# The second bias of a quantized feed-forward block, rounded as 128 by 4 columns instead of as a row

### Which function is being tuned?

```python
def quant_bias_int32(b, s_in, s_w):
    s = s_in * s_w                       # s_w: one scale per output feature
    return jnp.round(b / s) * s

def quant_linear(x, w, b):
    xq, s_in = quant_act_uint8(x)        # s_in: one scale, from the maximum over all of x
    wq, s_w = quant_weight_int8_perchannel(w)
    return einsum('btd,fd->btf', xq, wq) + quant_bias_int32(b, s_in, s_w)

h = relu(quant_linear(layernorm(x), w1, b1))
x = x + quant_linear(h, w2, b2)
```

### What was edited?

The bias is loaded as 128 x 4 (feature c * 128 + p on partition p, column c) instead of as a row that is the same on every partition. After tile 3 of the first batch VectorE makes the column of output scales, rounds the bias on 128 x 4, and widens the result to 4 x 128 columns. After tile 9 of that batch TensorE turns it with four transposes into bank 5; VectorE scales the row of scales in one operation after tile 8 and copies the row of biases out of bank 5 after tile 15.

```diff
--- before.py
+++ after.py
@@ -239,7 +239,7 @@
         w8 = sb("w8", [P, 2, D], I8, x_nat_at + 2 * D * 4)
         wb = sb("wb", [P, 2, D], BF16, x_nat_at + 2 * D * 4 + 2 * D)
         at[0] = c_nat_at
-        s_w2_wide = sb("s_w2_wide", [P, KT, P], F32)
+        wide = sb("wide", [P, KT, P], F32)
         sc = sb("sc", [P, 8], F32)
         g_xmax, g_xall, s_in, inv_in, g_hmax, g_hall, s_h, inv_h = (sc[:, i:i + 1] for i in range(8))
         am1, s_w1, inv_w1 = (sb(n, [P, FT], F32) for n in ("am1", "s_w1", "inv_w1"))
@@ -248,7 +248,8 @@
         at[0] = group_at
         b2_row = sb("b2_row", [P, D], F32)
         scale2_row = sb("scale2_row", [P, D], F32)
-        rnd_a, rnd_b, rnd_c = (sb(n, [P, P], F32) for n in ("rnd_a", "rnd_b", "rnd_c"))
+        rnd_a, rnd_b, rnd_c = (sb(n, [P, FT], F32) for n in ("rnd_a", "rnd_b", "rnd_c"))
+        b2_c, scale2_c = (sb(n, [P, KT], F32) for n in ("b2_c", "scale2_c"))
         zero = sb("zero", [P, 1], F32)
         xq8 = sb("xq8", [P, TT, D], U8)
         xqb = sb("xqb", [P, TT, D], BF16)
@@ -483,9 +484,9 @@
             sp.wait_ge(scores_ready, B * UN // 2)
             for t in range(TT):
                 load_x1(0, t)
-            with nc.allow_non_contiguous_dma(reason="2048 biases, once"):
+            with nc.allow_non_contiguous_dma(reason="2560 biases, once"):
                 sp.dma_start(b1_c[:, :], b1.rearrange("(c p) -> p c", p=P)).then_inc(small2_in, 16)
-            sp.dma_start(b2_row[:, :], b2.partition_broadcast(P)).then_inc(small2_in, 16)
+                sp.dma_start(b2_c[:, :], b2.rearrange("(c p) -> p c", p=P)).then_inc(small2_in, 16)
             for t in range(1, TT):
                 store_x1(B - 1, t)
             for t in range(TT):
@@ -870,16 +871,20 @@
                 first_product(n)
 
             pe.wait_ge(w2_placed, W2_PARTS)
-            pe.wait_ge(wide_ready, 1)
-            for m in range(KT):
-                tr = pe.transpose(banks[:, 4, cut(m)], s_w2_wide[:, m, :], ident[:, :])
-            tr.then_inc(row_turned, 1)
+            def turn_row(i):
+
+                pe.wait_ge(wide_ready, i + 1)
+                for m in range(KT):
+                    tr = pe.transpose(banks[:, 4 + i, cut(m)], wide[:, m, :], ident[:, :])
+                tr.then_inc(row_turned, 1)
+
+            turn_row(0)
             pe.wait_ge(acc1_taken, B * FT)
 
 
             for k in range(B):
                 if k == 1:
-                    pe.wait_ge(rows_ready, D // P)
+                    pe.wait_ge(rows_ready, 2)
                 if k >= 2:
                     pe.wait_ge(scaled_ready, (k - 1) * TT)
                 for f in range(FT):
@@ -888,6 +893,8 @@
                         mm = pe.matmul(sum_bank(k, t), hq[:, (k * FT + f) % HQ, cut(t)], w2T[:, f, :],
                                        start=(f == 0), stop=(f == FT - 1))
                     mm.then_inc(hq_used, 1)
+                    if k == 0 and f == 9:
+                        turn_row(1)
 
 
         @block.scalar
@@ -1364,8 +1371,9 @@
 
             dve.memset(zero[:, :], 0.0).then_inc(zero_ready, 1)
             dve.wait_ge(zero_ready, 1)
-            def round_bias(dst, b_, s_, ra, rb, rc, ready=None):
-
+            def round_bias(dst, b_, s_, n):
+
+                ra, rb, rc = rnd_a[:, 0:n], rnd_b[:, 0:n], rnd_c[:, 0:n]
                 big, magic = float(1 << 22), 1.5 * float(1 << 23)
                 link(dve.reciprocal(ra, s_))
                 link(dve.tensor_tensor(ra, b_, ra, ALU.mult))
@@ -1374,20 +1382,16 @@
                 link(dve.tensor_scalar(rc, rb, magic, None, ALU.add))
                 link(dve.tensor_scalar(rc, rc, magic, None, ALU.subtract))
                 link(dve.tensor_tensor(ra, ra, rc, ALU.add))
-                last = dve.tensor_tensor(dst, ra, s_, ALU.mult)
-                if ready is None:
-                    link(last)
-                else:
-                    last.then_inc(ready, 1)
+                link(dve.tensor_tensor(dst, ra, s_, ALU.mult))
 
             for n in range(B):
                 first_product(n)
                 if n == KT:
-                    dve.tensor_copy(s_w2_wide[:, :, :], s_w2[:, :].unsqueeze(2).to_broadcast([P, KT, P])
+                    dve.tensor_copy(wide[:, :, :], s_w2[:, :].unsqueeze(2).to_broadcast([P, KT, P])
                                     ).then_inc(wide_ready, 1)
                     link(dve.tensor_scalar(s1[:, :], s_w1[:, :], s_in, None, ALU.mult))
                     dve.wait_ge(small2_in, 32)
-                    round_bias(b1q[:, :], b1_c[:, :], s1[:, :], rnd_a[:, 0:FT], rnd_b[:, 0:FT], rnd_c[:, 0:FT])
+                    round_bias(b1q[:, :], b1_c[:, :], s1[:, :], FT)
             dve.wait_ge(acc1_taken, B * FT)
 
 
@@ -1402,13 +1406,19 @@
             dve.tensor_scalar(h_scale[:, :], s1[:, :], inv_h, None, ALU.mult)
             dve.tensor_scalar(h_bias[:, :], b1q[:, :], inv_h, None, ALU.mult).then_inc(h_steps, 1)
 
-            def output_rows(part):
-
-                c = slice(part * P, (part + 1) * P)
+            def round_b2():
+
+                link(dve.tensor_scalar(scale2_c[:, :], s_w2[:, :], s_h, None, ALU.mult))
+                round_bias(b2_c[:, :], b2_c[:, :], scale2_c[:, :], KT)
                 dve.wait_ge(row_turned, 1)
-                link(dve.tensor_scalar(scale2_row[:, c], banks[:, 4, c], s_h, None, ALU.mult))
-                round_bias(b2_row[:, c], b2_row[:, c], scale2_row[:, c], rnd_a[:, :], rnd_b[:, :], rnd_c[:, :],
-                           rows_ready)
+                dve.tensor_copy(wide[:, :, :], b2_c[:, :].unsqueeze(2).to_broadcast([P, KT, P])).then_inc(wide_ready, 1)
+
+            def scale_row():
+                dve.tensor_scalar(scale2_row[:, :], banks[:, 4, :], s_h, None, ALU.mult).then_inc(rows_ready, 1)
+
+            def b2_to_row():
+                dve.wait_ge(row_turned, 2)
+                dve.tensor_copy(b2_row[:, :], banks[:, 5, :]).then_inc(rows_ready, 1)
 
             def hidden(k, f):
                 dve.wait_ge(h8_ready, k * FT + (f + 1))
@@ -1436,9 +1446,12 @@
 
             for f in range(FT):
                 hidden(0, f)
-                if f % 4 == 3:
-                    output_rows(f // 4)
-            dve.wait_ge(rows_ready, D // P)
+                if f == 3:
+                    round_b2()
+                if f == 8:
+                    scale_row()
+            b2_to_row()
+            dve.wait_ge(rows_ready, 2)
             for k in range(B - 1):
                 for f in range(FT):
                     hidden(k + 1, f)
```

### What did one profiled run look like?

One profiled execution on the slowest core, in us unless ns is written; L12 is line 12 of the kernel. 1 busy time (PEld: TensorE's weight loads), 2 busy tenths in 40 slices (PEclk: granted clock), 3 DMA queues, 4 the chain that ended last, 5 costly groups with the idle time before them and its releaser, 6 DMA issues.

```text
span 964.3 us, 19358 instructions
## 1 busy us (share of the span) xinstructions
PE 875.9 (91%) x6724; PEld 588.3 (61%) x6724; DVE 743.3 (77%) x2246; ACT 559.1 (58%) x1695; POOL 422.4 (44%) x491
## 2 busy tenths in 40 slices
PE   3789999999999999999999999855678999889996
PEld 3666777777777777777777777633534544334442
DVE  3556768777868778777877876778768888799997
ACT  2446565665666565665665665556157733279983
POOL 1135865865874875775776677434200000000000
PEclk9998999999999999999999999955779999899999
DMA  9300020120120220220220220170346665659973
GB/s 291 123 1 2 7 94 24 56 88 34 57 88 23 67 89 23 68 89 24 66 89 13 78 89 12 47 293 1 81 149 227 232 228 207 255 160 371 345 276 101
DMA packets 48465, 110.05 MB, mean 114 GB/s; under 512 B 7537, under 2 KB 7537, under 8 KB 47857
## 3 DMA queue, kind: packets, MB, share of 16 engines
q1 hardware_dynamic: 48368, 108.82, 33.0%
HBM read 73.67 MB, written 35.13 MB: 113 GB/s over the span
## 4 chain that ended last, share of the span: by engine, by line
PE 56%; issue 22%; DVE 14%; ACT 6%; POOL 1%; POOLq 0%; ACTq 0%; DVEq 0%
PE banks L656 25%; PE banks L888 10%; PE banks L736 6%; PE banks L747 6%; PE banks L766 5%; PE banks L693 3%; ACT probs L931 2%; DVE neg_max L1184 2%; DVE pT L1193 2%; DVE banks L1171 2%; DVE res_stats L1158 1%; ACT q_group L920 1%; DVE stats L1113 1%; DVE banks L1179 1%; ACT wb L952 1%
## 5 line engine op out<-in xcount | busy, mean ns | idle before, releaser
L602 POOL TENSOR_TENSOR pT<-pT,sides_T 128x512 f32<-128x512 f32 x128 | 165.5, 1293 | 157.8 <-ACT pT L941 156.0
L931 ACT ACTIVATE probs<-banks,neg_max 128x128 f32<-128x128 f32 x512 | 182.3, 373 | 26.4 <-DVE neg_max L1184 23.9
L611 POOL TENSOR_TENSOR probs<-probs,recip 128x512 f32<-128x512 f32 x128 | 133.0, 1048 | 73.2 <-DVE recip L1189 72.7
L1171 DVE COPY_PREDICATED banks<-below,banks 128x256 f32<-128x256 int32 x256 | 96.6, 424 | 82.7 <-issue 82.2
L941 ACT COPY pT<-banks 128x512 f32<-128x512 f32 x128 | 75.3, 588 | 125.7 <-PE banks L747 125.7
L861 PE MATMUL banks<-xqT,w1T 128*128 128x512 bf16 x512 | 120.4, 385 | 0.5 <-DVE xqT L1334 0.5
L888 PE MATMUL banks<-w2T,hq 128*128 128x512 bf16 x512 | 113.8, 385 | 7.0 <-DVE hq L1418 7.0
L766 PE MATMUL banks<-pT,v 128*32 128x128 f32 x2048 | 86.5, 287 | 23.7 <-DVE pT L1193 23.7
L931 ACT ACTIVATION_READ_ACCUMULATOR probs<-banks,neg_max 128x1 f32 x512 | 107.9, 211 | 0.0
L1184 DVE TENSOR_REDUCE neg_max<-banks 128x2 f32<-128x256 f32 x256 | 95.8, 417 | 0.0
L888 PEld LDWEIGHTS banks<-w2T,hq 128*128 128x128 bf16 x512 | 50.4, 99 | 70.1 <-issue 7.6
(11 more groups left out here) (159 smaller groups left out, 1908.6 us busy)
## 6 DMA issues: line engine op xcount, KB each, us to landing
h_groups<-ring SPq DMA_DIRECT2D x14, 768.0 KB, 3.8
c_nat<-in_ctx SPq DMA_DIRECT2D x8, 1024.0 KB, 7.7
x_rows<-res SPq DMA_DIRECT2D x32, 256.0 KB, 2.0
x_in<-x_rows SPq DMA_DIRECT2D x32, 256.0 KB, 4.0
x_res<-x_rows SPq DMA_DIRECT2D x32, 256.0 KB, 5.0
h_groups<-ring SPq DMA_DIRECT2D x14, 512.0 KB, 2.9
x_nat<-in_x SPq DMA_DIRECT2D x8, 768.0 KB, 5.5
res<-in_x SPq DMA_DIRECT2D x24, 256.0 KB, 3.2
```

Source lines behind the costliest of these rows:

```text
L602: pool.tensor_tensor(pT[:, 2, :].rearrange("p (h q) -> p h q", h=HG), pT[:, 0, :].rearrange("p (h q) -> p h q", h=HG), sides_T[:, 1, :].un ...
L611: pool.tensor_tensor(probs[:, r, :, :], probs[:, r, :, :], recip[:, r, :].unsqueeze(2).to_broadcast([P, HG, P]), ALU.mult).then_inc(probs_ ...
L931: last = act.activation(probs[:, r, h, :], score_bank[h][:, n * 2 * P:n * 2 * P + P], ACT.Exp, scale=-1.0, bias=neg_max[:, r, h:h + 1], ac ...
L1171: last = dve.copy_predicated(four[:, :, 0, :], below[:, :].bitcast(I32).unsqueeze(1).to_broadcast([P, 2, P]), four[:, :, 1, :])
```

### What were the times without the change?

| what | us |
|---|---|
| median of 3 runs | 967.52 |
| the profiled execution's own time | 966.05 |
| its span in the profile | 964.3 |
| PE busy | 875.9 (91%) |
| DVE (VectorE) busy | 743.3 (77%) |
| ACT (ScalarE) busy | 559.1 (58%) |
| POOL (GpSimd) busy | 422.4 (44%) |

### What was expected?

TensorE was taken to set the time, with gaps at the second pass's head on the path: 3.06 us of gaps and some 0.3 us of run-outs, less 0.60 us for transposes, took 967.5 to 964.8 us, range 963.4 to 966.4.

### What happened to the run time?

About level: a run takes 0.41% less time than it did.

After the change the kernel takes 962.44 us, the median of 5 runs (961.42 to 963.17), against 967.17 us for 5 runs of the kernel before (964.8 to 969.27). The ratio is 0.9959, with a 95% interval of 0.9943 to 0.9976: 4.73 us less by the medians, 2.3 to 5.5 us by the interval. The profiled execution took 961.42 us, its span is 959.7 us (964.3 before).

What follows compares the result with a forecast made beforehand.

Steps and rivals of the forecast that it cites:

- mechanism: Head of the second pass: VectorE's casts and quarter roundings of the second bias hold up the first batch's matmuls on TensorE.
- 3.4 us in which TensorE runs dry: Second pass, first batch: VectorE rounds a quarter of the second bias after every fourth tile, some 3.4 us, leaving TensorE dry.
- the sum for the second pass: Gaps and run-outs go, four transposes come into TensorE's stream: net about 2.7 us less, from 967.5 to 964.8 us.
- 3.06 us of gaps: TensorE's idle gaps in the second pass's first batch, 0.74 + 1.05 + 1.27 us, were to go.
- 0.3 us of run-outs: Some 0.3 us for a matmul's run-out at the end of each block in the first batch was to go.
- 0.60 us for the four added transposes: Four more transposes in TensorE's stream were to cost 0.60 us, as their twins took before.
- the range: Whole kernel after the change: 963.4 to 966.4 us around the predicted 964.8 us.
- TensorE did not starve: First batch: column work ends near 844, over a microsecond before the first 16 matmuls are done, so TensorE should not starve.
- The row of biases came back: First batch: the row returns near 852, before the batch ends near 856.5, so the second batch's wait should cost nothing.
- The load by columns held nothing up: Between the passes: word-by-word load could delay input tiles 4.7 us, giving 969.5 us, but they issue some 10 us later; slower 0.03.

### Why was the prediction wrong in size, and where its mechanism held?

**The mechanism held.** The main cause of the faster kernel is that VectorE no longer rounds a quarter of the second bias at 128 x 128 after every fourth tile of the second pass's first batch: three of the four roundings had kept TensorE waiting 0.74, 1.05 and 1.27 us for the next tile. Each rounding with its scaling took VectorE away for some 3.4 us, and the first one (up to 844.88 us) made no wait, as TensorE, at half speed until 844.82 us, ran its first 32 matmuls without a gap; so the prediction's 3.4 us in which TensorE runs dry were never that long. From the reduction of the hidden maximum to the first scaling of the last batch the kernel took 119.45 us before and 116.16 us after, 3.29 us less. With the rounding alone left out of the kernel before, this stretch took 115.90 us, so nothing else is needed for that gain. When the columns' rounding ran three times in a row, the wait came back, 1.56 us, and the stretch took 118.08 us.

**Why the columns are so cheap.** A tensor-tensor operation took 0.29 us on 128 x 128 and 0.16 us on 128 x 4, so that 124 columns less saved only 0.13 us of it and what is left is nearly all fixed; the reciprocal took 0.95 us and 0.18 us. Before, eight operations and a scaling ran four times, on values that were the same on all partitions; after, eight and a scaling run once. The Trainium skill, page "VectorE: DVE Perf Modes", section on the TRN2 errata, gives (N + 151) / 0.96 ns for an fp32 tensor_tensor add, found to hold for N of 512 and 2048; carried down to 128 and 4 it makes 291 and 161 ns, as an estimate. The trace agrees, with 292 to 293 ns and 161 ns.

**The step that failed first: the sum for the second pass.** The prediction took 3.06 us of gaps and 0.3 us of run-outs, less 0.60 us for the four added transposes, and came to 2.7 us; the stretch from the hidden maximum's reduction to the last batch's first scaling shows 3.29 us. Three terms were off by some 0.2 us each. The transposes took 0.44 us of TensorE's chain: the 0.60 us was the span of their twins between the passes, with the run-out of the last one (its time beyond the moment at which a next matmul could start), which in a stream overlaps the next matmul. There were three run-outs, one ahead of each wait, 0.17 us each by 3.63 us for 16 matmuls at 0.216 us, so 0.51 us and not 0.3 us. And TensorE's granted clock, 0.50 at the start of this pass, rose 5.26 us after the first matmul before and 4.93 us after the change, 0.33 us sooner, which is worth half of that, since a matmul took twice as long at 0.50. So 3.06 + 0.51 - 0.44 + 0.17 = 3.30 us. With the rounding left out, no transposes added and the clock rising 5.29 us after the first matmul, the gain was 3.55 us, where 3.06 + 0.51 is 3.57 us. The sooner rise isn't owed to the change: in the changed kernel with the row of the bias loaded as well, and the same instructions in this pass, the stretch took 116.34 us, and the clock rose 5.30 us after the first matmul.

**The step that failed second: the range.** With 3.3 us in place of 2.7 us the forecast would have been 964.2 us, still within the range; what put the measured 962.44 us below it is a scatter that the range left out. It reached from 963.4 to 966.4 us, 3 us in all, and took a median of three runs, 967.52 us, as fixed; two more runs made it 967.17 us. In six profiled executions the first store of the last batch's x1, issued ahead of the first edited instruction, stood between 688.90 and 692.84 us, and the stages ahead of the first pass ended between 699.52 and 703.49 us; ten runs of the kernel without the rounding lay between 958.07 and 965.21 us. The measured 4.73 us is 1.4 us more than the second pass gained. In the two profiled executions the rest lies 1.01 us ahead of the first pass, nearly all of it already there before the first changed load was issued, and 0.33 us in the first pass, which took 135.8 or 136.2 us in kernels with the same code there. The scatter goes with TensorE's granted clock in stages with the same code: from 625 to 690 us its mean was 0.58 before and 0.63 after, and 0.58 again in the changed kernel with the row loaded as well; from 20 to 120 us it was 0.95 before and 0.90 with the rounding left out, where the first reduction came 2.69 us later. The runs thus give no sign that the change brought the rest; 3.3 us lie within the interval of 2.3 to 5.5 us, so that the measured time fell below the range is in part luck. In another series, with the kernel before at 965.26 us, two kernels with the change and a side edit that should cost nothing took 961.07 us (the scales scaled in quarters) and 962.65 us (the row loaded as well), 4.2 and 2.6 us less; of runs with like mean clocks, 0.954 or 0.957, they lay 2.6 to 4.1 us under the kernel before. Whether some tenths of a microsecond beyond the second pass are owed to the change stays open.

**What it had right besides.** TensorE did not starve during the columns' work: the cast of tile 4 ended at 842.98 us, with TensorE still busy on the first tiles. The row of biases came back at 850.60 us (forecast: near 852 on the clock of the profile before, which runs 1.34 us later at this place), before the first batch's end near 855 us, and the second batch began with no wait. The load by columns held nothing up: four bytes at a time, it took the queue 3.10 us, the row before 3.18 us; it landed 5.0 us after its issue, the row 6.4 us; and the next input tiles were issued 6.4 us after the queue was done with it, as before.

### What carries over to other kernels?

When values are the same on every partition, do the arithmetic once, as a column, and spread the result with a transpose; at a width of 4 an operation costs its fixed part, and four transposes in TensorE's stream cost 0.44 us here. Such work is free only as long as it is shorter than the lead that the engine has over the one it feeds: here 1.5 us at the pass's start, and 3.2 us of extra operations turned into a wait of 1.56 us. Before a range is given, see how far the stages that a change doesn't touch scatter: here by 4 us, more than the gain. The granted clock of each stage and run tells which runs can be compared.

### What did the runs show of the hardware?

The reciprocal does not scale as the other operations: 0.95 us on 128 x 128 is 0.66 us more than a tensor-tensor operation, so it was a third of each quarter's rounding of 2.8 us (0.95 + 4 x 0.29 + 3 x 0.23). TensorE's granted clock was 0.50 (1.2 GHz) at the second pass's start and rose to 1.00 (2.4 GHz) between 4.9 and 5.3 us after its first matmul, 4.93 and 5.30 us in two kernels with the same instructions there: a scatter of 0.2 us in the time. With the columns' rounding run three times the clock stayed at 1.00 through the wait of 1.56 us; the stretch grew by 1.92 us, about the wait, a run-out of 0.17 us and 0.2 us for a clock that rose at 5.33 us. From 20 to 120 us, in the same code, the clock's mean was 0.90 in one execution and 0.95 in another, and a load at the end of it was issued 2.84 us later.
